# A decoder layer with a mixture of experts on eight cores: the experts' biases move from the gathered tiles to a matmul in the output stage, and loads and casts are moved with them

## The chip, the cores and the metric

One Trainium2 chip, 8 cores. Each core runs the same program on one of the 8 sequences of the input, with its own copy of the weights; the cores exchange nothing. The metric is the device time of the slowest core in microseconds (us), and the number given for a kernel is the median of its runs.

Engines are called by the names of the profile: PE does matmuls and transposes (PEld is its weight load, which overlaps), DVE, ACT and POOL do elementwise work, SP only issues transfers. A transfer is issued by one engine (SP, POOL or ACT) and carried out by 16 DMA engines that all queues share. POOL's queue is the only one that converts f32 to bf16 on the way ("cast") and the one that gathers rows by an index.

## The reference, cut to what matters

For every sequence x (2048 rows of 1024):

```python
xn = layernorm(x)
# attention branch
h = rms_norm(xn) * ln1
q, k = unit_norm(h @ Wq), unit_norm(h @ Wk)      # 16 heads of 64
v = h @ Wv
p = softmax(causal(scale * (q @ k.T + rel_bias[bucket])))
y = (p @ v) @ Wo + xn
z = relu((rms_norm(y) * ln2) @ W1) @ W2          # hidden size 4096
attn = z + y
# experts branch: 8 experts with weights and 2 null experts, top 2 of 10
g = softmax(xn @ gate_w.T + gate_b)
w, sel = top_k(g, 2); w = w * (sel < 8); w = w / sum(w)
ffn = sum_e combine[t, e] * (xn @ expert_w[e] + expert_b[e])
out = x + attn + ffn
```

`combine` is a 2048 x 8 matrix with at most two nonzero values in a row. Its product with `expert_b` (8 x 1024) is the part that the change computes in another place.

## The kernel before, in words

The kernel is written by hand, engine by engine: `sync_prog`, `pool_prog`, `pe_prog`, `act_prog` and `dve_prog` each list what one engine does, in the order in which it does it, and semaphores (`wait_ge`, `then_inc`) tie them together. An engine that waits holds up everything that stands behind the wait in its own list. Five stages follow each other on PE:

1. **Start.** x comes in 16 tiles of 128 rows. A tile is loaded by SP (L357, L358, L370, into two buffers `xt`), DVE takes its moments (`moments`, L1093), ACT the factors (`stats`, L927), DVE the normed rows (`rows`, L1102), PE turns them (`turn`, L628), ACT copies (`cols`, L941), DVE writes the columns `xT` (L1110). POOL issues the casting loads of Wq, Wk and Wv (L486), then for each tile writes the bf16 rows `xr` (L493), which SP stores (L366), and issues four casts of experts' weights (L497, 64 in all) into a scratch in DRAM. SP loads tile t once the `xr` of tile t-2 is there.
2. **Projections.** 96 units of 8 matmuls (L685, L691), 24 for each block of four tiles. The tables by which tokens are sorted to experts are computed by DVE between the last 20 units (`gate_...`, L1164 to L1292); 32 small matmuls behind the last unit (L720) give `idS`, the list of rows that each expert slot gathers.
3. **Attention** with experts between. 320 steps of scores (L745, L753), exponentials on ACT (L1019) and values and row sums (L766, L771). Between the steps PE works on 138 pieces of the experts (`part`, L776): 46 slots of 128 gathered rows, each with one piece of transposes (T) and two of matmuls (O). POOL gathers the rows `xg` (L505, two buffers), the expert's weights `wm` (L512) and the expert's bias rows `bm` (L517). DVE evacuates a piece (L1418, L1425), the latter adding `bm`. POOL also issues, one each 20 steps, the loads and casts of W1 and W2 for the last stage (L522, L527, L530), 1 MB each as written, and Wo.
4. **Output stage.** For each of 16 tiles: PE multiplies by Wo (L863), ACT makes `xnb`, the layernormed row tile, from a reloaded tile of x called `xo` (`y_xn`, L1023), DVE adds both to `yt` (`y_out`, L1443), ACT takes the norm's factor (`y_norm`, L1030), DVE writes the normed tile `y16` (`y_norm`, L1454), PE turns it (L847). POOL adds `yt` to `xo` (L588), SP stores the sum in a scratch (L421) and loads a later tile of x into the buffer that is free (`xo_load`, L395). There are four `xo` buffers; the first four loads are issued ahead of the stage.
5. **Hidden layer.** 2048 matmuls for W1 and W2 (L889, L906), and DVE adds stored sum, two gathered expert rows and the result (L1477, L1485).

What sets the order in stage 4 are these lists. DVE:

```python
        y_out(0)
        for t in range(NTT):
            if t + 1 < NTT:
                y_out(t + 1)
            y_norm(t)
```

and `y_out(t)` waits for tile t of Wo, for `xnb` of tile t and for POOL's sum of tile t-2. SP, in the iteration of tile t, waits for POOL's sum of tile t, stores it, and then loads x for tile t+2.

## Time and profile before

| what | us |
|---|---|
| median of 3 runs (1436.3 to 1441.31) | 1437.81 |
| the profiled execution | 1438.07 |
| its span on the slowest core (core 1) | 1436.5 |
| shortest span of a core (core 5) | 1406.5 |
| first matmul of a projection unit | 57.9 |
| first scores of the attention | 309.7 |
| first matmul of the output stage | 890.7 |
| first matmul with W1 | 984.3 |
| PE busy in the span | 1265.5 |
| DVE / ACT / POOL busy | 510.4 / 646.6 / 334.4 |

The profiled execution lies 1.57 us above its own span (work before the first and behind the last instruction) and 0.26 us above the median of the runs. In the 40 slices of the profile the 16 DMA engines are 90% busy or more from the first slice to the sixth, and 50 to 90% in the attention. TensorE's granted clock is full in most slices and 0.7 to 0.9 where PE has waited.

### The profile page before, as it was taken

How to read it: one execution, taken by the hardware profiler on the slowest of the kernel's cores; microseconds unless marked ns; L12 is line 12 of the kernel's file. 1: busy time of each engine (PE TensorE's matmuls, PEld its weight loads, DVE VectorE, ACT ScalarE, POOL GpSimd, SP SyncE). 2: the span in 40 equal slices, each digit the busy share in tenths (PEclk: the TensorE clock that was granted, in tenths of full speed). 3: DMA queues.
4: the chain of work that ended last, by engine and by line, in shares of the span. 5: the costliest groups of instructions: out<-in, count | busy, mean ns of one | idle time of the engine just before them, and what ended most of it. 6: DMA issues, size and time to landing. Idle time of an engine off the chain costs nothing.

```text
span 1436.5 us, 20806 instructions; the slowest of 8 cores (1406.5 to 1436.5 us)
## 1 busy us (share of the span) xinstructions
PE 1265.5 (88%) x7078; PEld 526.4 (37%) x7078; DVE 510.4 (36%) x588; ACT 646.6 (45%) x1172; POOL 334.4 (23%) x334
## 2 busy tenths in 40 slices
PE   1687999968999989988986999678999999999998
PEld 0343444422333333323332333333444444444443
DVE  2345454653444434523443443565112012002002
ACT  1373566526666756654754662565301300300310
POOL 7443433011222322323231220442101001001000
PEclk9999999979999999999998999899999999999999
DMA  8999998026778897898999785767314113213203
GB/s 155 180 139 143 141 150 115 11 80 163 214 197 225 210 230 171 227 204 194 236 193 205 185 178 171 272 241 266 105 53 152 32 44 121 70 43 119 74 30 103
DMA packets 59017, 216.98 MB, mean 151 GB/s; under 512 B 7010, under 2 KB 9114, under 8 KB 53796
## 3 DMA queue, kind: packets, MB, share of 16 engines
q0 software_dynamic: 33728, 131.09, 46.4%
q1 hardware_dynamic: 24804, 84.54, 17.4%
q8 instruction: 62, 1.02, 0.3%
q14 instruction: 39, 0.32, 0.1%
q10 hardware_dynamic: 384, 0.02, 0.0%
HBM read 212.45 MB, written 74.47 MB: 200 GB/s over the span
## 4 chain that ended last, share of the span: by engine, by line
PE 68%; DMA 14%; DVE 7%; issue 6%; ACT 3%; POOL 3%; ACTq 0%; DVEq 0%; SPq 0%; POOLq 0%
PE ps L906 15%; PE ps L889 15%; PE ps L796 9%; DMA xg<-xnscr,idS 7%; PE ps L766 5%; PE ps L691 5%; PE ps L745 5%; PE ps L771 3%; DMA xt<-x 2%; PE ps L753 2%; DMA xo<-x 2%; DVE yd L1407 2%; PE ps L685 2%; PE psh L793 1%; PE ps L634 1%
## 5 line engine op out<-in xcount | busy, mean ns | idle before, releaser
L1019 ACT ACTIVATE pt<-ps,fb 128x512 bf16<-128x512 f32 (+3 forms) x640 | 359.6, 620 | 209.5 <-PE ps L753 109.0
L796 PE MATMUL ps<-wm,xgt 128*128 128x512 bf16 x736 | 210.2, 389 | 17.3 <-DVE og L1425 9.7
L889 PE MATMUL ps<-yn,w1r 128*128 128x512 bf16 x1024 | 223.3, 381 | 0.0
L906 PE MATMUL ps<-w2r,h 128*128 128x512 bf16 x1024 | 221.7, 379 | 0.0
L1074 ACT ACTIVATE h<-ps 128x512 bf16<-128x512 f32 x128 | 76.3, 597 | 308.5 <-PE ps L889 308.5
L1425 DVE TENSOR_TENSOR og<-ps,bm 128x512 f32<-128x512 f32 x92 | 62.3, 678 | 236.8 <-PE ps L796 227.3
L889 PEld LDWEIGHTS ps<-yn,w1r 128*128 128x128 bf16 x1024 | 100.5, 98 | 121.1 <-issue 1.6
L906 PEld LDWEIGHTS ps<-w2r,h 128*128 128x128 bf16 x1024 | 100.2, 98 | 120.9
L766 PE MATMUL ps<-pt,vtl 128*64 128x512 bf16 (+3 forms) x640 | 122.3, 378 | 15.5 <-DVE yd L1407 13.8
L598 POOL DMA_INDIRECT gr<-ygscr,gix x32 | 30.7, 959 | 397.0 <-DVE ro L1477 387.3
L745 PE MATMUL ps<-q,k 64*128 64x512 bf16 (+3 forms) x640 | 117.3, 363 | 5.8 <-DVE idS L1372 3.5
L771 PE MATMUL ps<-pt,ones 128*64 128x512 bf16 (+3 forms) x640 | 115.4, 356 | 0.0
L1477 DVE SCALAR_TENSOR_TENSOR ro<-gr,wk,ro 128x1024 f32<-128x1024 f32 x32 | 41.1, 1285 | 206.8 <-DMA ro<-accscr 116.3
L1412 DVE RECIPROCAL yd<-yd 128x512 f32<-128x512 f32 x32 | 107.3, 3353 | 3.3
L493 POOL TENSOR_SCALAR xr<-xt,mv,rstd 128x1024 bf16<-128x1024 f32 x16 | 65.0, 4060 | 115.3 <-ACT rstd L939 115.2
L796 PEld LDWEIGHTS ps<-wm,xgt 128*128 128x128 bf16 x736 | 60.9, 99 | 80.2 <-issue 53.5
L505 POOL DMA_INDIRECT xg<-xnscr,idS x46 | 45.0, 979 | 168.2 <-PE psh L793 160.8
L766 PEld LDWEIGHTS ps<-pt,vtl 128*64 128x64 bf16 x640 | 36.2, 107 | 126.2 <-issue 120.2
L1485 DVE TENSOR_TENSOR ro<-ps,ro 128x1024 f32<-128x1024 f32 x16 | 19.5, 1220 | 175.5 <-PE ps L906 175.5
L745 PEld LDWEIGHTS ps<-q,k 64*128 64x128 bf16 x640 | 31.0, 93 | 122.4 <-issue 120.0
L512 POOL DMA_INDIRECT wm<-wescr,wix x23 | 22.6, 982 | 202.9 <-PE ps L796 125.7
L685 PE MATMUL ps<-wvS,xT 128*128 128x512 bf16 x256 | 64.5, 399 | 4.9 <-DVE q L1137 4.9
(179 smaller groups left out, 1298.7 us busy)
## 6 DMA issues: line engine op xcount, KB each, us to landing
ygscr<-og SPq DMA_DIRECT2D x46, 512.0 KB
wescr<-ew POOLq DMA_DIRECT2D x64, 256.0 KB, 31.4
xt<-x SPq DMA_DIRECT2D x16, 512.0 KB, 17.3
w2scr<-W POOLq DMA_DIRECT2D x8, 1024.0 KB
xo<-x SPq DMA_DIRECT2D x16, 512.0 KB, 5.7
accscr<-xo SPq DMA_DIRECT2D x16, 512.0 KB, 3.1
w2r<-w2scr SPq DMA_DIRECT2D x8, 1024.0 KB, 8.6
ro<-accscr SPq DMA_DIRECT2D x16, 512.0 KB, 3.2
```

Source lines behind the costliest of these rows:

```text
L493: e.tensor_scalar(xr[t % 2][:, :], xt[t % 2][:, :], mv[:, 2 * t:2 * t + 1], rstd[:, t:t + 1], ALU.subtract, ALU.mult).then_inc(pool_xr, 1)
L685: m = e.matmul(bank[:, 0:512], X[:, k * 512 + (c // 2) * 128:k * 512 + (c // 2 + 1) * 128], WV[:, k * D + (c % 2) * 512:k * D + (c % 2 + 1 ...
L691: m = e.matmul(bank[:, 0:512], W[:, k * D + c * 128:k * D + (c + 1) * 128], X[:, k * 512:(k + 1) * 512], start=(k == 0), stop=(k == 7))
L745: m = e.matmul(pb[2 * (n % 2) + j][:, q0:512], K16[c][64 * j:64 * j + 64, kt * 128:(kt + 1) * 128], Q16[c][64 * j:64 * j + 64, b * 512 + q ...
L766: e.matmul(pb[4][64 * j:64 * j + 64, q0:512], VtL[kt][:, c * 128 + 64 * j:c * 128 + 64 * j + 64], Pt[(2 * n + j) % 8][:, q0:512], start=(k ...
L771: m = e.matmul(pb[5][64 * j:64 * j + 64, q0:512], ones[:, 0:64], Pt[(2 * n + j) % 8][:, q0:512], start=(kt == 0), stop=(kt == 4 * b + 3))
L796: m = e.matmul(pb[6 + i % 2][:, 0:512], XGT[s % 2][:, k * 128:(k + 1) * 128], Wm[s // 2 % 2][:, k * D + hf * 512:k * D + (hf + 1) * 512], ...
L889: i = e.matmul(pb[FB[j % 4]][:, 0:512], W1R[:, k * HID + j * 128:k * HID + (j + 1) * 128], YN16[:, k * T + b * 512:k * T + (b + 1) * 512], ...
L906: i = e.matmul(pb[4 + (u % 2) * 2 + hf][:, 0:512], H16[hk][:, o * 128:(o + 1) * 128], W2R[hk // 4][:, hk % 4 * D + hf * 512:hk % 4 * D + ( ...
L1019: e.activation(Pt[u % 8][:, q0:512], pb[2 * (n % 2) + j][:, q0:512], AF.Exp, bias=fb[:, h:h + 1]).then_inc(act_exp, 1)
L1074: e.activation(H16[j][:, :], pb[FB[j % 4]][:, 0:512], AF.Relu).then_inc(act_h, 1)
L1412: e.reciprocal(yd[p][:, 512:1024], yd[p][:, 512:1024]).then_inc(dve_rc, 1)
```

## The change

- **Biases.** The gathers of bias rows go, and DVE's evacuation of an expert piece is a plain copy. Instead DVE builds a 2048 x 24 matrix `cwp` of combine weights (high part, low part and high part again, in bf16) and `EBt`, 24 rows of high and low parts of the biases; PE turns the first into `CWT` in the attention's steps 6 and 7. In the output stage PE multiplies both (`biases`, two matmuls a tile), and DVE adds the product to `xo` (`y_biases`, behind `y_norm`). POOL's sum waits for that.
- **Banks.** Wo's products use two pairs of PSUM banks in turn, not three.
- **Start.** x tiles 0 to 3 have a buffer each and are loaded at once. Wq's casts are issued near the beginning, Wk's and Wv's behind POOL's constants, with no wait for the x tiles. Experts' casts start with tile 4, 16 for three tiles.
- **One-hots.** The last `gate_places` and the 32 matmuls that give `idS` (now L847 of the changed kernel) move into the attention, the matmuls to step 5. Expert pieces start at step 16, not 12.
- **Attention.** Three buffers for gathered rows (they are asked for three slots ahead), six for exponentials. W1's and W2's casts are issued in quarters, one each 5 steps.
- **W2.** Half of it is no longer cast into a scratch in the attention: POOL loads it with a cast behind the output stage. SP loads the other half behind the output stage, no longer between its tiles.
- **Store of the experts' outputs.** The wait for the last of them moves from ACT (ahead of `xnb` of tile 0) to DVE (ahead of `yt` of tile 1), and the first four loads of `xo` go out two slots earlier.

```diff
...
-    first, behind = 12, 40
+    first, behind = 16, 40
...
-    xt = [at(f"xt{i}", (128, D), F32, (168 + 4 * i) * KB) for i in range(2)]
+    xt = [at(f"xt{i}", (128, D), F32, (168, 172, 152, 156)[i] * KB) for i in range(4)]
...
+        x_load(0)
+        x_load(1)
         e.dma_start(gwS[:, :], w_d["gw"][:, :]).then_inc(ld_c, 16)
         e.dma_start(EsS[:, :], w_d["E"][:, :]).then_inc(ld_c, 16)
+        x_load(2)
+        x_load(3)
         e.wait_ge(pool_set, NPSET)
...
-            if t < NTT:
+            if t < 4:
                 e.wait_ge(dve_xn, t - 1)
-                e.dma_start(xt[t % 2][:, :], x_d[t * 128:(t + 1) * 128, :]
-                            ).then_inc(ld_x[t % 2], 16)
+                x_load(t + 2)
+            if 6 <= t < NTT:
+                e.wait_ge(dve_xn, t - 1)
+                x_load(t)
             if t == 6:
...
+        e.wait_ge(dve_u, len(UNITS))
+        for i in range(3):
+            e.dma_start(EBf[8 * i:8 * i + 8, :], w_d["eb"][:, :]).then_inc(ld_eb, 16)
...
-            if i == P_O[NSL - 1, 0]:
+            if i == P_O[NSL - 3, 1]:
...
-            if t >= 8 and t % 2 == 0:
-                w2_load(t // 2 - 4)
...
+        w_load(WQ, "Wq", ld_wq)
...
-        e.wait_ge(ld_c, 16 * NCONST)
-        e.wait_ge(ld_x[0], 16)
-        e.wait_ge(ld_x[1], 16)
-        for i, nm in enumerate(("Wq", "Wk", "Wv")):
-            W, s = (WQ, WK, WV)[i], (ld_wq, ld_wk, ld_wv)[i]
-            for k in range(8):
-                e.dma_start(W[:, k * D:(k + 1) * D], w_d[nm][k * 128:(k + 1) * 128, :]
-                            ).then_inc(s, 16)
+        w_load(WK, "Wk", ld_wk)
...
-            for i in range(4 * t, 4 * t + 4):
+            for i in range(max(0, t - 4) * 16 // 3, max(0, t - 3) * 16 // 3):
...
-            if s >= 2:
-                e.wait_ge(pe_m, P_T[s - 2] + 1)
-            e.indirect_dma_start(XG[s % 2][:, :], None, xn_d[:, :],
+            if s >= 3:
...
-            if g >= 2:
-                e.wait_ge(dve_m, P_O[2 * g - 3, 1] + 1)
-            e.indirect_dma_start(Bm[g % 2][:, :], None, w_d["eb"][:, :],
-                                 bass.IndirectOffsetOnAxis(ap=bix[:, g:g + 1], axis=0)
-                                 ).then_inc(ld_bm[g % 2], 16)
...
+            if n % 5 == 0:
+                i = n // 5
+                if i < 12:
+                    w1_load(2 + i // 4, i % 4)
+                elif i < 28:
+                    w1_cast(i // 4 - 3, i % 4)
+                elif i < 44:
+                    w2_cast(i - 28)
...
-            e.wait_ge(ld_xo[t % 4], 16 * (t // 4 + 1))
-            e.wait_ge(act_xn, t + 1)
+            e.wait_ge(dve_xb, t + 1)
...
+        e.wait_ge(pe_b, NTT)
+        for i in range(4, 8):
+            w2_load(i)
...
+        def places():
+            e.wait_ge(dve_g, NG)
+            e.wait_ge(dve_vs, 2)
+            for t in range(2 * NTT):
+                m = e.matmul(pb[7][:, 0:2 * NSL],
+                             rB[t // NTT][:, t % NTT * 128:(t % NTT + 1) * 128],
+                             rA[t // NTT][:, t % NTT * 2 * NSL:(t % NTT + 1) * 2 * NSL],
+                             start=(t == 0), stop=(t == 2 * NTT - 1))
+            m.then_inc(pe_id, 1)
...
+            if n == 5:
+                places()
+            if n in (6, 7):
+                weights_turn(n - 6)
...
+        def biases(t):
+            if t >= 1:
+                e.wait_ge(dve_xb, t)
+            for hf in range(2):
+                i = e.matmul(pb[4 + hf][:, 0:512], CWT[:, t * 128:(t + 1) * 128],
+                             EBt[:, hf * 512:(hf + 1) * 512], start=True, stop=True)
+            i.then_inc(pe_b, 1)
...
-            if t == 2:
-                e.wait_ge(dve_yc, 32)
             if t == 12:
                 e.wait_ge(pool_y, 40)
-            if t >= 3:
-                e.wait_ge(dve_yt, t - 2)
+            if t >= 2:
+                e.wait_ge(dve_yt, t - 1)
...
+            if t == 1:
+                e.wait_ge(dve_yc, 32)
+            if t >= 1:
+                biases(t - 1)
+        biases(NTT - 1)
...
-            if n in (88, 90):
-                gate_rows((n - 88) // 2)
-            if n in (89, 91):
-                gate_places((n - 89) // 2)
+            if n in (88, 91):
+                gate_rows((n - 88) // 3)
+            if n == 90:
+                gate_places(0)
             if n == len(UNITS):
-                e.wait_ge(pe_id, 1)
...
+        for k in range(2):
+            e.wait_ge(dve_cwp, 1)
+            TT_(c3((ga, lg)[k], 8, NEXP), c3(oh[k], 8, NEXP),
+                A(wk[k], 0, [[NTT, 128], [1, NTT], [0, 8]]), ALU.mult).then_inc(dve_cwp, 1)
...
+        e.wait_ge(ld_eb, 48)
+        e.tensor_copy(EBt[:, :], EBf[:, :]).then_inc(dve_eb, 1)
+        e.wait_ge(dve_eb, 1)
+        TT_(EBf[:, :], EBf[:, :], EBt[:, :], ALU.subtract).then_inc(dve_eb, 1)
+        e.wait_ge(dve_eb, 2)
+        TS(EBf[:, :], EBf[:, :], lopart[0:24, :], None, ALU.mult).then_inc(dve_eb, 1)
+        e.wait_ge(dve_eb, 3)
+        STT(EBt[:, :], EBt[:, :], hipart[0:24, :], EBf[:, :], ALU.mult, ALU.add
+            ).then_inc(dve_eb, 1)
...
+        block_out(0)
+        e.wait_ge(pe_id, 1)
+        e.tensor_copy(idT[:, :], pb[7][:, NSL:2 * NSL]).then_inc(dve_id, 1)
+        e.wait_ge(dve_id, 1)
+        STT(idS[:, :], pb[7][:, 0:NSL], 128.0, idT[:, :], ALU.mult, ALU.add
+            ).then_inc(dve_id, 1)
+        for hf in range(2):
+            e.wait_ge(pe_cw, hf + 1)
...
+            if t == 1:
+                e.wait_ge(st_yg[0], 16 * ((NSL + 1) // 2))
+                e.wait_ge(st_yg[1], 16 * (NSL // 2))
+            e.tensor_tensor(yt[p][:, :], ps[:, p * 1024:(p + 1) * 1024],
                             xnb[p][:, :], ALU.add).then_inc(dve_yt, 1)
...
+        def y_biases(t):
+            e.wait_ge(pe_b, t + 1)
+            e.wait_ge(act_xn, t + 1)
+            e.wait_ge(ld_xo[t % 4], 16 * (t // 4 + 1))
+            e.tensor_tensor(xo[t % 4][:, :], ps[:, 2048:3072], xo[t % 4][:, :], ALU.add
+                            ).then_inc(dve_xb, 1)
...
             y_norm(t)
+            y_biases(t)
...
```

The order of DVE in the output stage before (`y_0`, `y_1` are the buffers of `y16`):

```order
L1425 TENSOR_TENSOR og_154<-ps,bm_145 128x512 x2
L1451 TENSOR_TENSOR yt_162<-ps,xnb_156 128x1024
L1451 TENSOR_TENSOR yt_163<-ps,xnb_157 128x1024
L1459 SCALAR_TENSOR_TENSOR y_0_164<-yt_162,r2c,ln2r 128x1024
L1451 TENSOR_TENSOR yt_162<-ps,xnb_156 128x1024
L1459 SCALAR_TENSOR_TENSOR y_1_165<-yt_163,r2c,ln2r 128x1024
```

and in the changed kernel, at the same place:

```order
L1546 TENSOR_TENSOR yt_166<-ps,xnb_160 128x1024
L1546 TENSOR_TENSOR yt_167<-ps,xnb_161 128x1024
L1554 SCALAR_TENSOR_TENSOR y_0_168<-yt_166,r2c,ln2r 128x1024
L1561 TENSOR_TENSOR xo_162<-ps,xo_162 128x1024
L1546 TENSOR_TENSOR yt_166<-ps,xnb_160 128x1024
L1554 SCALAR_TENSOR_TENSOR y_1_169<-yt_167,r2c,ln2r 128x1024
L1561 TENSOR_TENSOR xo_163<-ps,xo_163 128x1024
```

The new instruction (L1561) of tile t stands behind the `yt` of tile t+1 and the `y16` of tile t.

PE in the first steps of the attention, changed kernel (`vsum` is the sum of all values, `rA` and `rB` the one-hots, `cwp` the combine weights, `pt` the exponentials):

```order
L878 MATMUL ps<-iden_f,vsum 128x1 x8
L792 MATMUL ps<-pt_134,vtl_54 64x128
L792 MATMUL ps<-pt_135,vtl_54 64x128
L797 MATMUL ps<-pt_134,ones 64x128
L797 MATMUL ps<-pt_135,ones 64x128
L771 MATMUL ps<-q_0_43,k_0_67 128x512 x2
L847 MATMUL ps<-rA_120,rB_122 128x92 x16
L847 MATMUL ps<-rA_121,rB_123 128x92 x16
```

Before, the two rows of 16 one-hot matmuls (then L720) stood ahead of the first scores; now five steps of attention come first.

POOL in the first third of the attention before, and then the changed kernel at the same place:

```order
L527 DMA w1scr<-W 32x16384
L505 DMA xg_147<-xnscr,idS 128x1024
L606 TENSOR_TENSOR q_3_46<-yd_141 128x512
L512 DMA wm_149<-wescr,wix 128x8192
L517 DMA bm_145<-eb,bix 128x1024
L505 DMA xg_148<-xnscr,idS 128x1024
```

```order
L550 DMA w1scr<-W 128x1024
L533 DMA xg_150<-xnscr,idS 128x1024
L641 TENSOR_TENSOR q_3_46<-yd_141 128x512
L550 DMA w1scr<-W 128x1024
L540 DMA wm_153<-wescr,wix 128x8192
L555 DMA w2scr<-W 128x1024
L533 DMA xg_151<-xnscr,idS 128x1024
```

A gather of rows now has at most quarter casts directly ahead of it on the queue, and the gather of bias rows is gone.

## Rows read from the trace of the kernel before

**Rows 1.** Busy time of each engine by stage, core 1, with clock and DMA share

```profile
core 1: us, PE busy (x) PEld busy (x) DVE busy (x) ACT busy (x) POOL busy (x), PEclk, DMA share, GB/s
309.70:890.70 581.00, 519.46 (x3369) 181.65 (x3370) 238.24 (x219) 359.59 (x640) 147.57 (x156) 0.96 0.84 200
890.70:984.30 93.60, 69.75 (x370) 33.20 (x369) 56.21 (x30) 51.38 (x84) 39.43 (x15) 0.91 0.76 261
984.30:1436.50 452.20, 444.89 (x2067) 201.73 (x2064) 65.47 (x51) 83.68 (x141) 33.05 (x33) 0.99 0.27 87
```

**Rows 2.** Timeline of the start: start us, us, engine, line, what [idle before]

```profile
26.69 0.53 SPq L370 DMA_DIRECT2D xt<-x  x1
37.68 1.29 DVE L1097 BATCH_NORM_STATS2 bst<-xt 128x6 f32<-128x512 f32 x2 [18.73 <-DMA xt<-x]
57.88 5.71 PE L691 MATMUL ps<-xT,wqS 128*128 128x512 bf16 x16
```

**Rows 3.** Timeline of the first block's projections, tile 7 of x

```profile
85.95 2.03 SPq L370 DMA_DIRECT2D xt<-x  x1
110.52 1.29 DVE L1097 BATCH_NORM_STATS2 bst<-xt 128x6 f32<-128x512 f32 x2 [8.77 <-DMA xt<-x]
```

**Rows 4.** Timeline between the last projection and the first experts

```profile
303.14 2.61 PE L720 MATMUL ps<-rA,rB 128*128 128x92 bf16 x32 [3.14 <-DVE rB L1290]
309.70 0.61 PE L745 MATMUL ps<-q,k 64*128 64x512 bf16 x2 [3.52 <-DVE idS L1372]
323.70 0.62 PE L830 MATMUL ps<-iden_f,vsum 1*128 1x1 f32 x8 [0.27 <-DVE vsum L1396]
```

**Rows 5.** What PE waited for in core 1's attention: us, times, longest

```profile
PE psh L793 <- DMA xg<-xnscr,idS: 25.2, 5, 12.0
```

**Rows 6.** Core 5: the same wait, then two lines' durations (min/median/max), first and last start

```profile
PE psh L793 <- DMA xg<-xnscr,idS: 9.1, 2, 8.8
...
L745 PE MATMUL ps<-q,k x640: 226/386/606, 304.7 to 847.1; 64*128 64x512 bf16 x128, 64*128 64x256 bf16 x32
...
L863 PE MATMUL ps<-wo_r,q x256: 379/379/631, 862.1 to 950.4; 128*128 128x512 bf16 x128
```

**Rows 7.** Timeline of the output stage, core 1, from one sum of POOL on

```profile
951.97 2.34 POOL L588 TENSOR_TENSOR xo<-xo,yt 128x1024 f32<-128x1024 f32 x1 [4.96 <-DVE yt L1451]
...
954.79 0.38 SPq L395 DMA_DIRECT2D xo<-x  x1
...
960.62 1.24 ACT L1027 ACTIVATE xnb<-xo,nmr,rstd 128x1024 f32<-128x1024 f32 x1 [2.86 <-DMA xo<-x]
...
962.17 1.22 DVE L1451 TENSOR_TENSOR yt<-ps,xnb 128x1024 f32<-128x1024 f32 x1 [1.77 <-ACT xnb L1027]
...
963.66 2.35 POOL L588 TENSOR_TENSOR xo<-xo,yt 128x1024 f32<-128x1024 f32 x1 [4.34 <-DVE yt L1451]
963.76 3.33 DVE L1459 SCALAR_TENSOR_TENSOR y<-yt,r2c,ln2r 128x1024 bf16<-128x1024 f32 x1 [0.36 <-ACT r2c L1041]
```

**Rows 8.** The same stage where no load of W2 is under way

```profile
931.70 0.72 SPq L395 DMA_DIRECT2D xo<-x  x1
...
933.27 1.28 DVE L1459 SCALAR_TENSOR_TENSOR y<-yt,r2c,ln2r 128x1024 bf16<-128x1024 f32 x1
...
936.10 1.24 ACT L1027 ACTIVATE xnb<-xo,nmr,rstd 128x1024 f32<-128x1024 f32 x1 [2.37 <-DMA xo<-x]
```

**Rows 9.** The stage's two ends on the timeline

```profile
900.78 2.37 ACT L1027 ACTIVATE xnb<-xo,nmr,rstd 128x1024 f32<-128x1024 f32 x2 [23.98 <-DMA ygscr<-og]
...
984.27 3.62 PE L889 MATMUL ps<-yn,w1r 128*128 128x512 bf16 x16
...
990.46 0.98 PE L847 MATMUL psh<-iden_b,y 128*128 128x128 bf16 x8 [2.57 <-ACT yn L1046]
```

**Rows 10.** DMA issues: line, count, KB each, median us to landing

```profile
ro<-accscr SPq DMA_DIRECT2D x16, 512.0 KB, 3.2
```

More of the change, by code:

```diff
@@ L275, in build_nc @@
     pblk = at("pblk", (128, 1), F32, SU + 384)
-    Pt = [at(f"pt{i}", (128, 512), BF16, (128 + i) * KB) for i in range(8)]
+    Pt = [at(f"pt{i}", (128, 512), BF16, (128 + i) * KB) for i in range(6)]
     yd = [at(f"yd{i}", (128, 1024), F32, (136 + 4 * i) * KB) for i in range(2)]
@@ L281, in build_nc @@
     ln2r = at("ln2r", (128, D), F32, 196 * KB)
-    Bm = [at(f"bm{i}", (128, D), F32, (120 + 4 * i) * KB) for i in range(2)]
-    XG = [at(f"xg{i}", (128, D), BF16, (200 + 2 * i) * KB) for i in range(2)]
+    CWT = at("cwt", (24, T), BF16, 120 * KB)
+    EBt = at("ebt", (24, D), BF16, 124 * KB)
+    cwp = at("cwp", (128, NTT * 24), BF16, 126 * KB)
+    EBf = at("ebf", (24, D), F32, 188 * KB)
+    idT = at("idt", (128, NSL), F32, 127 * KB)
+    XG = [at(f"xg{i}", (128, D), BF16, (134, 200, 202)[i] * KB) for i in range(3)]
     Wm = [at(f"wm{i}", (128, 8 * D), BF16, (152 + 16 * i) * KB) for i in range(2)]
@@ L306, in build_nc @@
     ld_c = sem("ld_c")
-    ld_x = [sem(f"ld_x{i}") for i in range(2)]
+    ld_x = [sem(f"ld_x{i}") for i in range(4)]
     st_xr = [sem(f"st_xr{i}") for i in range(2)]
@@ L425, in sync_prog @@
                 xo_load(t + 2)
-        e.wait_ge(pe_wo, NTT)
-        for i in range(4, 8):
+        for i in range(4):
             w2_load(i)
@@ L540, in pool_prog @@
         e.wait_ge(dve_id, 2)
-        for s in range(2):
+        for s in range(3):
             xg_load(s)
@@ L1257, in gate_rows @@
             e.wait_ge(dve_g, n + 2)
[L1258 removed]
+            TR(gc(8 + k), c3(ga, 8, NEXP), AX.X, ALU.add).then_inc(dve_g, 1)
             e.wait_ge(dve_g, n + 3)
```

202 lines of the change are left out of this document (112 added, 90 removed).

## The prediction, made before the changed kernel was run

> **What bounds the kernel now.** I read the stage table first [rows 1]: from the first W1 matmul at 984.3 to the end PE is busy 444.9 of 452.2 us at a clock of 0.99, so nothing in the change can shorten that stage. The attention takes 581.0 us with PE busy 519.5, the output stage 93.6 with 69.8. The timeline of the start [rows 2] shows DVE idle 18.7 us for the third tile of x, and the first projection at 57.9. The end of the projections [rows 4] shows PE waiting for one-hots, doing 32 small matmuls, and waiting for `idS`. In the attention PE waits 25.2 us in five places for gathered rows [rows 5]. The output stage is bound by no engine but by a ring over `xo` buffers: POOL's sum of a tile ends at 954.31, SP issues the load of the tile after next at 954.79, ACT starts on it at 960.62, DVE's `yt` at 962.17, POOL's sum at 963.66 [rows 7]. From sum to sum that is 11.69 us for two tiles, 5.8 us a tile.
>
> **Start.** The third tile is now loaded at once. From its moments (37.68) to the first unit (57.88) took 20.2 us, and DVE was free for them at 18.95 [rows 2]; so the first unit could start at 39.2. Wq's casts, issued some 8 us earlier, now share the DMA engines with the x tiles: I add 3 and take 42, a gain of 16. The ends: 39 and 52 (the third tile then lands near 32, not far from before). The Trainium skill, page "DMA: Bandwidth & Descriptors", section "Queues, rings and completion order", says a DMA engine serves its queues in turn, packet by packet, so the x loads on SP's queue would not stand behind all of Wq on POOL's; no row here separates the two.
>
> **Tile 7.** Its load was issued at 85.95 and used at 110.52, after 8.8 us of idle DVE, which stalls PE in turn [rows 3]. The experts' casts ahead of it are now at most 10, not 24. It has 15.8 us before anyone waits; I take all 8.8, say 9. The ends: 9 and 0. Later tiles carry 5.3 casts instead of 4 each; see the rivals.
>
> **End of the projections.** 3.14 us of wait and 2.61 of matmuls go from before the attention; `idS` (3.52) is no longer waited for, but the last K must still be normed, which fills most of that gap [rows 4]. DVE also lags less behind PE in the last units. I take 8 together; the ends are 6 and 12. So the attention starts 33 us earlier, near 277.
>
> **Attention.** Core 5 shows what it costs with fewer late gathers: 862.1 - 304.7 = 557.4 us with 9.1 us of such waits [rows 6], against 581.0 with 25.2 on core 1 [rows 1, 5]. That is 23.6 us for 16.1 us of waits, 1.47 each (PE's clock falls after a stall too). With no waits: 557.4 - 13.3 = 544. A third buffer asks a slot earlier, and a gather has quarter casts, not 1 MB ones, directly ahead of it, and no bias rows. Added: 2.6 for the one-hots [rows 4]; 16 transposes, where 8 in the output stage took 0.98 at the lower clock [rows 9], so 1 to 2. DVE reaches `vsum` later, since the last one-hots and the ten new operations on `cwp` and `EBt` stand before it, and PE needs it 14.0 us after the first scores [rows 4]; it was in time by 0.3. The wait is between 0 and 6, I take 2. The first gathers wait for `idS` in step 6 and serve step 16: 0 to 3, I take 1. POOL issues 32 transfers more (quarters for whole ones) and 23 fewer (bias rows), and is busy 148 of 581 us [rows 1]; they hide there. The plain copy in place of the add costs DVE nothing. Sum 544 + 7 = 551, 30 less than core 1 now. The ends: 544 and 575 (the gathers stay late behind `wm`).
>
> **Output stage.** This is the large term, and it is a loss. `y_biases(t)` stands on DVE behind `y_out(t+1)` and `y_norm(t)`, and POOL's sum of t waits for it. `y_out(t+1)` waits for the load of x tile t+1, and SP issues that only behind POOL's sum of t-1. So the sum of t now follows from the sum of t-1: the ring closes once per tile, not once per two. Its length:
>
> - sum's end to issue of the load: 0.48 [rows 7]
> - issue to `xnb`'s start: 4.40 with no load of W2 under way [rows 8]; 5.83 with one [rows 7]. W2's loads leave this stage, so 4.40
> - `xnb`'s start to `y16`'s start, with `yt` beside it: 963.76 - 960.62 = 3.14 [rows 7]
> - `y16`: 1.28 with POOL idle [rows 8]
> - the new add: as `yt`, same shape, also from PSUM: 1.22 [rows 7]
> - to POOL's start 0.27, and its sum 2.35 [rows 7]
>
> Together 13.14 us a tile. `y16` took 3.33 beside POOL's sum, ending 1.1 us after it [rows 7], and 1.28 started before it [rows 8]; in the new ring POOL rests meanwhile. The Trainium skill, page "SBUF — State Buffer", section "SBUF: two separate sides", says DVE and GpSimd hold a shared pair of ports in turn and exclusively, for DVE with two inputs in SBUF; the trace agrees. If `y16` kept 3.33, the sum would be 25 us higher.
>
> The beginning: Wo's product of tile 1 is there 7.2 us after the stage's start (3.62 for 16 such matmuls [rows 9]). `yt` of tile 1 waits for the last store of experts' outputs, before 10.1 us after that start [rows 1, 9], now with the first `xo` loads out of its way; I take 8.0. Sum of tile 0: 8.0 + 1.22 + 1.28 + 1.22 + 0.27 + 2.35 = 14.3. The `yt` of a tile also waits for the sum two before it, so each next one takes the same 6.34 even with x at hand: tile 2 at 27.0. From there the loads are in the ring, 12 steps: tile 14 at 27.0 + 157.7 = 184.7. PE's last bias product waits for DVE's add of tile 14, 2.6 before that, and takes under 0.5: W1 starts 182.5 us after the stage's start. Before it was 93.6 and a hole of 2.57 behind it [rows 1, 9], 96.2. The loss is 86. PE's own 32 bias matmuls (0.23 each) are hidden in its waits. The ends: with loads as quick as those of the last stage (3.2, [rows 10], so 12.08 a tile) 74; with 5.83 a tile and the store at 10.1, 106.
>
> **Sum.** 1436.5 - 33 - 30 + 86 = 1459.5 of span, and 1.57 around it: 1461. The profiled execution is within 0.3 us of the median of the runs, so this is also the forecast for the median, against 1437.8. About 0.3% (4.3 us) is what a measurement of this kernel can tell from no change.
>
> **Rivals.**
>
> - *Transfers land as fast as they can (faster).* The DMA engines are relieved of bias rows, half of W2 and, at the start, of the casts. Then the output stage loses only 74, the attention starts 40 earlier (19 + 9 + 12, all upper ends) and takes 544 (37 gained): 1436.5 + 74 - 40 - 37 + 1.6 = 1435, not slower than now. It decides at the ring: with my gains of 63 upstream the break-even is a step of 11.2 us, with 77 it is 12.4. For it: 3.2 us for equal loads in the last stage. Against it: SP issues a store of 512 KB just ahead of each load in both places, and 4.4 us was the measured time here.
> - *Gathers stay late.* `wm` (2 MB) still stands ahead of `xg` on the queue, and core 1's longest wait was 12.0 [rows 5]. The attention then gains 10: 1481.
> - *The ring keeps its slow loads*: 5.83 a tile and the late store, 1461 + 20 = 1481. Against it: the W2 loads that explained them are gone.
> - *The start does not do what it says.* Wq delays the x tiles to a first unit at 52, and the denser casts from tile 4 on make two or three later tiles as late as tile 7 was: 10 + 9 lost, 1480.
>
> **Chances.** Forecast 0.48 (own range 1446 to 1474); fast transfers 0.17; late gathers 0.14; slow loads 0.12; start 0.09. The fast case lies near -0.2%: 0.10 of it I put below -0.3% and 0.07 within 0.3%, with 0.04 of the forecast's lower tail: faster 0.10, within 0.3% 0.11, slower 0.79. The range runs from 1437, which most of the fast case passes, to 1488.
>
> **What would show it.** In the changed kernel: the first unit near 42 and no long wait of DVE for x; first scores near 277; no wait of PE for `xg` beyond a few us; Wo to W1 182 us, with `xo<-x` on the chain of waits in every tile and POOL's sums 13 us apart. The forecast is wrong if those sums stand 11 us apart or less, or if the stage before W1 begins later than 840.

## The result, and the profile after

The changed kernel takes 1486.07 us in the median of 4 runs (1484.32 to 1486.54); the kernel before, run beside it, 1439.56. The ratio is 1.0322, with a 95% interval of 1.0296 to 1.0348: 3.2% slower, 46.5 us. The forecast was 23 us slower (1461, range 1437 to 1488). The sign is the forecast one, and so is the mechanism of the output stage, which makes the loss; the size is not: the loss came out twice as large. The profiled execution took 1484.32 us, with a span of 1482.7 on core 3.
Here is core 3 of the changed kernel by stage. The columns are those of [rows 1]: length, busy time of PE, PE's weight load, DVE, ACT and POOL with their instructions, granted clock, DMA share.

```profile
core 3: us, PE busy (x) PEld busy (x) DVE busy (x) ACT busy (x) POOL busy (x), PEclk, DMA share, GB/s
0.00:49.10 49.10, 16.55 (x113) 10.31 (x114) 18.81 (x39) 10.33 (x30) 32.37 (x56) 1.00 1.01 195
49.10:286.60 237.50, 211.11 (x1137) 97.30 (x1136) 125.71 (x239) 141.72 (x278) 83.48 (x76) 0.98 0.84 116
286.60:851.90 565.30, 521.23 (x3417) 183.30 (x3418) 250.60 (x241) 360.09 (x640) 145.00 (x165) 0.96 0.69 180
851.90:1032.50 180.60, 104.20 (x401) 40.64 (x400) 57.18 (x48) 57.13 (x94) 33.72 (x15) 0.73 0.29 102
1032.50:1482.70 450.20, 444.84 (x2065) 201.61 (x2064) 63.24 (x50) 78.23 (x130) 36.95 (x38) 0.99 0.33 96
```

Read against [rows 1] and the forecast of each stage:

| stage, us | before, core 1 | predicted | after, core 3 |
|---|---|---|---|
| to the first unit | 57.9 | 42 | 49.1 |
| projections, to the first scores | 251.8 | 234.7 | 237.5 |
| attention | 581.0 | 551 | 565.3 |
| Wo to W1 | 93.6 | 182.5 | 180.6 |
| W1 to the end | 452.2 | 449.3 | 450.2 |

(The forecast of the last row is that of the whole less the others; it leaves out the hole of 2.57 us [rows 9].)

Output stage: it doubled, PE is busy 104 of 181 us, and the granted clock fell to 0.73, where it was 0.91 (1 is 2.4 GHz, 0.5 the lower level of 1.2). On the timeline (start, length, engine, line, what, count, idle time before with its releaser) one turn of it, from one of POOL's sums to the next, looks like this:

```profile
913.25 1.22 DVE L1561 TENSOR_TENSOR xo<-ps,xo 128x1024 f32<-128x1024 f32 x1
...
914.62 2.34 POOL L619 TENSOR_TENSOR xo<-xo,yt 128x1024 f32<-128x1024 f32 x1 [10.84 <-DVE xo L1561]
...
917.49 0.37 SPq L424 DMA_DIRECT2D xo<-x  x1
921.80 1.24 ACT L1092 ACTIVATE xnb<-xo,nmr,rstd 128x1024 f32<-128x1024 f32 x1 [9.02 <-DMA xo<-x]
...
923.35 1.22 DVE L1546 TENSOR_TENSOR yt<-ps,xnb 128x1024 f32<-128x1024 f32 x1 [8.88 <-ACT xnb L1092]
...
924.93 1.28 DVE L1554 SCALAR_TENSOR_TENSOR y<-yt,r2c,ln2r 128x1024 bf16<-128x1024 f32 x1 [0.36 <-ACT r2c L1106]
...
926.13 1.22 DVE L1561 TENSOR_TENSOR xo<-ps,xo 128x1024 f32<-128x1024 f32 x1
...
927.50 2.34 POOL L619 TENSOR_TENSOR xo<-xo,yt 128x1024 f32<-128x1024 f32 x1 [10.54 <-DVE xo L1561]
...
930.32 0.38 SPq L424 DMA_DIRECT2D xo<-x  x1
```

From sum to sum it is 12.88 us for one tile (13.00 in the mean of the twelve such steps on this core); before it was 11.69 for two [rows 7]. Each row hangs on the one above it, through the load of x. `y16` (L1554) takes 1.28 us with POOL at rest, as assumed; the ports that the Trainium skill speaks of (page "SBUF — State Buffer", section "SBUF: two separate sides") cost nothing here.

Attention: these are the first of PE's waits on core 3 (what PE waited for: us, times, longest).

```profile
PE ps L822 <- DVE og L1502: 19.4, 9, 3.1
PE ps L792 <- DVE yd L1486: 13.5, 26, 0.9
```

The waits for gathered rows [rows 5] are gone on every core. In their place stands `og`, the evacuation of an expert piece, which was half of that in the kernel before (core 1):

```profile
PE ps L796 <- DVE og L1425: 9.7, 6, 2.2
```

Start: the small constants came late. The first row is from the kernel before (core 1), the three others from the changed one (core 3).

```profile
8.41 1.28 ACT L924 ACT_TABLE_LOAD   x1 [8.41 <-DMA gbB<-gb]
```

```profile
16.36 1.00 PE L654 MATMUL ps<-iden_f,gwS 10*128 10x10 f32 x8 [16.36 <-DMA gbB<-gb]
...
18.45 0.81 DVE L1171 TENSOR_SCALAR xn<-xt,mv,s2c 128x1024 f32<-128x1024 f32 x1 [10.39 <-ACT lnv L1002]
...
27.82 1.28 DVE L1161 BATCH_NORM_STATS2 bst<-xt 128x6 f32<-128x512 f32 x2
```

`gbB` is the last issued of seven small loads, which ACT and PE both wait for before they touch a tile. The seven share one semaphore, so the rows show when all of them had landed: 8 us later. DVE then waits 10.4 us for ACT at tile 0, but not for the third tile of x, which was the wait of [rows 2].

Projections: PE's wait for the normed rows of tile 7, here from the kernel before (core 1), is gone but for 0.6 us.

```profile
PE ps L634 <- DVE xn L1107: 8.6, 1, 8.6
```

In the changed kernel (core 3) DVE waits for tile 8 instead. The columns `xT` of tile 7 stand behind that wait in its list, and PE needs them:

```profile
107.56 1.29 DVE L1161 BATCH_NORM_STATS2 bst<-xt 128x6 f32<-128x512 f32 x2 [4.60 <-DMA xt<-x]
...
110.26 1.22 DVE L1181 TENSOR_TENSOR xT<-xf,ln1c 128x1024 bf16<-128x1024 f32 x1
...
111.62 1.86 PE L726 MATMUL ps<-xT,wqS 128*128 128x512 bf16 x4 [3.26 <-DVE xT L1181]
```

### The profile page after: what moved, and what is told of

The parts are those of the page before. It is cut to its first block, busy times and chain, and to the rows that moved or that the text cites. A ratio compares the mean times of both kernels' runs of the same rounds, so it can differ in the third digit from the quotient of the medians.

```text
span 1482.7 us, 20891 instructions; the slowest of 8 cores (1471.8 to 1482.7 us)
## 1 busy us (share of the span) xinstructions
PE 1297.9 (88%) x7126; PEld 533.2 (36%) x7126; DVE 515.5 (35%) x615; ACT 647.5 (44%) x1172; POOL 331.5 (22%) x349
## 4 chain that ended last, share of the span: by engine, by line
PE 71%; DVE 8%; issue 7%; DMA 6%; ACT 4%; POOL 3%; ACTq 0%; DVEq 0%; SPq 0%; POOLq 0%
PE ps L954 15%; PE ps L972 15%; PE ps L822 11%; PE ps L792 6%; PE ps L771 6%; PE ps L726 6%; PE ps L797 4%; DMA xo<-x 3%; PE ps L779 3%; DVE yd L1486 2%; POOL xo L619 2%; PE ps L720 2%; PE psh L819 1%; DVE xo L1561 1%; DMA xt<-x 1%
## 5 line engine op out<-in xcount | busy, mean ns | idle before, releaser
L1502 DVE COPY og<-ps 128x512 f32<-128x512 f32 x92 | 62.1, 676 | 233.4 <-PE ps L822 233.2
L923 PE MATMUL ps<-wo_r,q 128*128 128x512 bf16 x256 | 78.2, 474 | 0.0
L1092 ACT ACTIVATE xnb<-xo,nmr,rstd 128x1024 f32<-128x1024 f32 x16 | 19.7, 1239 | 128.0 <-DMA xo<-x 113.2
L619 POOL TENSOR_TENSOR xo<-xo,yt 128x1024 f32<-128x1024 f32 x16 | 37.5, 2342 | 155.5 <-DVE xo L1561 155.5
## 6 DMA issues: line engine op xcount, KB each, us to landing
xt<-x SPq DMA_DIRECT2D x16, 512.0 KB, 15.8
```

The costliest lines, as they stand in the source:

```text
L619: e.tensor_tensor(xo[t % 4][:, :], xo[t % 4][:, :], yt[t % 2][:, :], ALU.add).then_inc(pool_r, 1)
L923: i = e.matmul(pb[(t % 2) * 2 + hf][:, 0:512], Q16[k][:, t * 128:(t + 1) * 128], WoR[:, k * D + hf * 512:k * D + (hf + 1) * 512], start=(k ...
```

## The experiments

In each comparison below the attention and the other stages are means over the eight cores of the profiled execution, worked out from the first matmul of each stage on each core; so is PE's wait for `xg` (gathered rows) and `og` inside the attention. They are steadier than one core: in the changed kernel the attention is 559 to 566 us by core. Ratios are to the kernel before, run on the same chip, with 95% intervals. "Ring" names the first experiment, on which most others are built.

| kernel | ratio | span | first unit | projections | attention | Wo to W1 | rest | xg | og |
|---|---|---|---|---|---|---|---|---|---|
| before | 1 | 1423.1 | 58.9 | 248.5 | 573.5 | 91.8 | 450.3 | 20.6 | 10.9 |
| changed | 1.0322 (1.0296 to 1.0348) | 1478.4 | 49.1 | 235.4 | 562.6 | 180.9 | 450.2 | 0.0 | 20.2 |
| ring | 0.9783 (0.9754 to 0.9812) | 1396.8 | 49.4 | 236.7 | 563.5 | 97.6 | 449.6 | 0.0 | 20.2 |
| ring_start | 0.9746 (0.9723 to 0.9769) | 1392.7 | 45.6 | 236.7 | 563.2 | 98.1 | 449.1 | 0.0 | 20.2 |
| ring_start2 | 0.9737 (0.9697 to 0.9777) | 1391.5 | 41.8 | 238.8 | 563.2 | 98.0 | 449.7 | 0.0 | 20.2 |
| before_first16 | 1.0023 (1.0006 to 1.0039) | 1431.5 | 59.1 | 247.1 | 582.8 | 93.2 | 449.2 | 24.0 | 16.7 |
| ring_first12 | 0.9691 (0.9657 to 0.9724) | 1385.4 | 49.2 | 235.6 | 554.4 | 97.0 | 449.2 | 0.0 | 11.0 |
| ring_rc | 0.9586 (0.9546 to 0.9627) | 1369.5 | 49.4 | 234.4 | 540.3 | 96.9 | 448.6 | 0.0 | 6.5 |
| before_rc, cores 4 to 7 | 0.9952 (0.9929 to 0.9974) | 1418.6 | 59.1 | 248.4 | 567.6 | 92.2 | 451.3 | 28.4 | 0.6 |
| before_xg3 | 0.9955 (0.9930 to 0.9981) | 1416.7 | 59.0 | 248.1 | 564.7 | 95.3 | 449.5 | 4.8 | 9.3 |
| before_quarters | 0.9969 (0.9946 to 0.9991) | 1417.5 | 59.1 | 247.7 | 566.8 | 93.9 | 450.0 | 12.1 | 9.8 |
| ring_xg2 | 0.9767 (0.9736 to 0.9797) | 1396.9 | 49.8 | 235.3 | 564.3 | 97.8 | 449.8 | 0.2 | 20.0 |
| best16 | 0.9553 (0.9536 to 0.9570) | 1366.8 | 41.8 | 239.3 | 540.0 | 97.4 | 448.3 | 0.0 | 6.6 |
| best12 | 0.9514 (0.9491 to 0.9537) | 1361.5 | 42.3 | 237.8 | 534.4 | 98.2 | 448.9 | 0.0 | 0.9 |

A ratio goes by the slowest of eight cores, and which core that is changes from execution to execution. In the mean of the eight cores over all executions that the ratios use, against the kernel before on the same chip, before_first16 is 8.1 us longer, and before_xg3 is 7.1, before_quarters 4.4 and before_rc 10.0 us shorter.

**1. The order that closes the ring.** The changed kernel with two lists reordered, nothing else:

```diff
         for t in range(NTT):
+            y_biases(t)
             if t + 1 < NTT:
                 y_out(t + 1)
             y_norm(t)
-            y_biases(t)
...
             i.then_inc(pe_wo, 1)
+            if t == 0:
+                e.wait_ge(dve_yc, 32)
+            biases(t)
...
-            if t == 1:
-                e.wait_ge(dve_yc, 32)
-            if t >= 1:
-                biases(t - 1)
-        biases(NTT - 1)
```

> The changed kernel with one edit: on DVE the add of the bias product of tile t stands ahead of the yt of tile t+1, and on PE the bias matmuls of tile t directly behind Wo's product of t. The arithmetic is the same. Theory (the order closes the xo ring once per tile): POOL's sums stand 11.5 to 12 us apart for two tiles instead of 12.9 for one, the stage from Wo to W1 takes 96 to 105 us instead of 180.6, and the whole 1400 to 1411 us, 76 to 85 less than the changed kernel. Rival (the added work itself, 16 adds of 1.22 us on DVE and slower y16 beside POOL, is what costs): the stage stays above 130 us and the whole above 1435. The start and the attention should not move (49.1 and 565 us).

Measured: 97.6 us for the stage instead of 180.9, and a ratio of 0.9783 instead of 1.0322; the whole took 1403.5 to 1405.8 us in the three executions that the ratio uses. The work is the same, so the order alone cost 83 us. POOL's sums on core 7 (slowest):

```profile
899.93 2.35 POOL L619 TENSOR_TENSOR xo<-xo,yt 128x1024 f32<-128x1024 f32 x1 [7.39 <-DVE xo L1559]
...
901.13 2.23 DVE L1552 SCALAR_TENSOR_TENSOR y<-yt,r2c,ln2r 128x1024 bf16<-128x1024 f32 x1 [0.21 <-ACT r2c L1104]
...
904.64 2.34 POOL L619 TENSOR_TENSOR xo<-xo,yt 128x1024 f32<-128x1024 f32 x1 [2.36 <-DVE xo L1559]
...
913.19 2.36 POOL L619 TENSOR_TENSOR xo<-xo,yt 128x1024 f32<-128x1024 f32 x1 [6.21 <-DVE xo L1559]
...
917.91 2.35 POOL L619 TENSOR_TENSOR xo<-xo,yt 128x1024 f32<-128x1024 f32 x1 [2.36 <-DVE xo L1559]
```

Two sums stand close together and then a load follows: 13.26 us for two tiles, where I had expected 11.5 to 12. With that order the stage is about 6 us longer than before (97.6 against 91.8): the net of the bias work that the change puts in and the loads of W2 that it takes out. `y16` now runs beside POOL again and takes 2.23 us.

**2. The start.** Here POOL waits for the small loads before it issues Wq's casts; the four x tiles stay at once.

```diff
+        e.wait_ge(ld_c, 16 * NCONST)
         w_load(WQ, "Wq", ld_wq)
```

> As the kernel of the run before, and POOL waits for the seven small constants before it issues Wq's casts; the four tiles of x are still loaded at once. Theory (the constants stood behind Wq's casts, landing at 16.3 us where they landed at 8.4 before, and everything up to the first unit is 8 us late for it): constants land near 8.5, first unit near 42, the whole 6 to 8 us less than the run before. Rival (the work on DVE and ACT behind tile 2, or Wq itself, which is now issued 7 us later, sets the first unit): first unit at 48 or later and less than 2 us between the two runs.

Half of it came: the first unit at 45.6 instead of 49.4, and the whole 0.4% less, with intervals that overlap. The small loads landed at 11.4, not at 8.4, since something else still delays them by 3 us; the two more tiles of x are the likely cause, which no run isolates. The edit also holds back what stands behind Wq in POOL's list, its constants and the casts of Wk and Wv, and DVE waits 1.85 us for the constants. PE's first work and DVE's wait on core 3:

```profile
11.46 0.99 PE L655 MATMUL ps<-iden_f,gwS 10*128 10x10 f32 x8 [11.46 <-DMA gbB<-gb]
...
19.71 0.29 DVE L1364 TENSOR_SCALAR blk<-s2i,pblk 128x128 bf16<-128x128 f32 x1 [1.85 <-POOL bas L514]
```

So the second version puts POOL's constants first and also takes the waits for the small loads out of the way of tiles 0 and 1:

```diff
-        w_load(WQ, "Wq", ld_wq)
...
+        e.wait_ge(ld_c, 16 * NCONST)
+        w_load(WQ, "Wq", ld_wq)
         w_load(WK, "Wk", ld_wk)
...
-        e.wait_ge(ld_c, 16 * NCONST)
-        e.activation(scale16[:, 1:2], scale16[:, 0:1], AF.Abs).then_inc(act_set, 1)
...
             cols(t, 0)
             cols(t, 1)
+            if t == 0:
+                e.wait_ge(ld_c, 16 * NCONST)
+                e.activation(scale16[:, 1:2], scale16[:, 0:1], AF.Abs).then_inc(act_set, 1)
...
             turn(t, 0)
             turn(t, 1)
+            if t == 0:
+                small()
```

`small` holds the ten matmuls on the constants with which PE's list began.

> The run ring with another start: POOL issues Wq's casts behind its constants and behind the arrival of the seven small loads (with Wk's and Wv's after them), ACT takes the factors of tiles 0 and 1 and the first copies before it waits for the small loads, and PE turns tile 0 before it works on the small ones. Theory (every step up to the moments of tile 2 hangs on the small loads; from these moments to the first unit it is 21 us in all kernels so far): moments of tile 2 at 16 to 20 us, first unit at 37 to 41, the whole 9 to 12 less than the run ring. Rival (Wq, issued some 10 us later, is then late): PE waits for Wq and the first unit stays at 45 or later.

On its timeline, core 3:

```profile
20.81 1.28 DVE L1164 BATCH_NORM_STATS2 bst<-xt 128x6 f32<-128x512 f32 x2
...
42.33 3.19 PE L728 MATMUL ps<-xT,wqS 128*128 128x512 bf16 x7
```

The mechanism holds: the third tile's moments are 7 us earlier than in the changed kernel, the first unit is 7.6 earlier than in ring, and from the one to the other it is 21.5 us, where it was 21.3 in the changed kernel and 20.2 in the one before. The gain in the whole is smaller than expected: the projections took 2.1 us more than in ring, and the mean span fell by 5.3. PE's wait for the columns `xT` of tile 7, behind DVE's wait for tile 8, grew from 1.4 to 3.3 us in the mean of the cores; that is most of the 2.1. The rival, that Wq would be late, is out: nothing waits for it.

**3. Where the expert pieces start.** The edit is one number, once undone in ring and once put alone into the kernel before.

```diff
-    first, behind = 12, 40
+    first, behind = 16, 40
```

> The kernel before with the expert pieces starting at step 16 instead of 12, nothing else. Theory (the new places of the pieces put evacuations behind DVE's reciprocals: PE's wait for og was 9.7 us in 6 places before and 19.4 in 9 in the changed kernel): the og wait rises to 17 to 21 us and the attention grows by 5 to 12 us if the waits for gathered rows stay. Rival (the og wait grew since gathers no longer delayed the pieces): og stays near 10 us while the xg waits are there, and the attention within 3 us of before.

> The kernel of the run ring (the changed kernel with the bias add put ahead of the next yt) with the expert pieces starting at step 12 again instead of 16. Theory (the new places of the pieces cost the attention about 9 us: putting step 16 into the kernel before lengthened its attention from 573.5 to 582.8 in the mean of eight cores): PE's wait for og falls from 20.2 us to about 11, the attention from 563.5 to 553 to 556 in the mean, the whole by 8 to 10 us to about 1396. Rival (in the changed kernel idS comes only after step 6, so an earlier start waits for the first gathered rows; and the four steps given back hardly matter): xg waits of 4 to 8 us come up and the attention stays at 560 to 565.

Both say 9 us: +9.3 in the attention of the kernel before, -9.1 in ring. The wait for `og` goes with it, 10.9 to 16.7 and 20.2 to 11.0, while that for `xgt` (the evacuation of a transposed piece) moves the other way, 7.4 to 3.2 and 3.2 to 6.8. PE's busy time changes with them, since its clock does: 515.2 to 519.0 and 518.6 to 514.4. In ring all that, with `yd` (+1.1), adds up to 8.7 of the 9.1 us. In the kernel before it comes, with `xg` (+3.4) and `yd` (-2.2), to 6.6 of the 9.3, and PE's wait for exponentials (`pt`, 0.9 to 3.1) is most of the rest. The whole moves by +0.2% and -0.9%, the mean of the cores over all executions by +8.1 and -11.2 us. How the place can matter is seen on the timeline of the changed kernel, core 3, at the end of a block of the attention:

```profile
404.60 1.22 DVE L1486 COPY yd<-ps 128x1024 f32<-128x1024 f32 x1 [2.27 <-PE ps L797]
404.68 0.82 PE L822 MATMUL ps<-wm,xgt 128*128 128x512 bf16 x3
...
405.93 3.35 DVE L1491 RECIPROCAL yd<-yd 128x512 f32<-128x512 f32 x1
...
409.20 0.63 DVE L1502 COPY og<-ps 128x512 f32<-128x512 f32 x1
...
410.18 0.81 PE L822 MATMUL ps<-wm,xgt 128*128 128x512 bf16 x3 [1.95 <-DVE og L1502]
```

The piece is finished at 405, while DVE is in the copy of the block. Its evacuation waits for the copy and for the 3.35 us of the reciprocal, and PE cannot begin the next piece but one without its bank. Which blocks are hit depends on where pieces end, so a shift by four steps can change it. How much of the 9 us is the reciprocal's is what experiments 4 and 6 tell.

**4. The reciprocal in halves.** If that reading is right, the reciprocal need not be in the way at all:

```diff
-            e.reciprocal(yd[p][:, 512:1024], yd[p][:, 512:1024]).then_inc(dve_rc, 1)
+            e.reciprocal(yd[p][:, 512:768], yd[p][:, 512:768]).then_inc(dve_rc, 1)
+            late.append(n)
...
+        def late_half():
+            if late:
+                p = late.pop() % 2
+                e.reciprocal(yd[p][:, 768:1024], yd[p][:, 768:1024]).then_inc(dve_rc, 1)
...
                 piece_out(done)
                 done += 1
+                late_half()
```

If no piece follows, the second half comes two steps later; POOL waits for both.

> The run ring with DVE's reciprocal of a finished block (512 columns, 3.35 us) cut into two halves, the second behind the next evacuation of an expert piece. Theory (the og waits, 20.2 us on each core, are pieces whose evacuation stands behind the copy and the reciprocal): og falls to 8 to 12 us and the attention from 563.5 to 550 to 557. Rival (the evacuation stands behind the copy of the block, or PE gives its time back later in other waits): og falls by less than 4, or yd's wait of 14.2 us grows by as much, and the attention stays within 3 us.

```profile
392.93 1.23 DVE L1484 COPY yd<-ps 128x1024 f32<-128x1024 f32 x1 [2.27 <-PE ps L797]
394.25 1.75 DVE L1489 RECIPROCAL yd<-yd 128x256 f32<-128x256 f32 x1
395.92 0.63 DVE L1508 COPY og<-ps 128x512 f32<-128x512 f32 x1
396.47 1.74 DVE L1497 RECIPROCAL yd<-yd 128x256 f32<-128x256 f32 x1
```

The same block on DVE, core 3: the evacuation begins 3.0 us after the block's copy began, not 4.6. The attention went to 540.3, more than the upper end of what I had expected: 23.2 us for 13.7 us of waits. The ratio is 0.9586. That is 1.7 us per us of wait. The rest is in PE's busy time, which fell by 8.7 us in the attention (518.6 to 509.9) for the same matmuls, as the mean granted clock of the attention rose from 0.965 to 0.980.

In the kernel before, the same edit:

> The kernel before with DVE's reciprocal of a finished block in two halves, the second behind the next evacuation of a piece, nothing else. In the changed kernel this took 13.7 us off the og waits and 23 off the attention. Theory (the evacuations' price is that of PE's wait times some 1.5, whatever the cause of the wait, and the places of the pieces decide how many are hit): og falls from 10.9 to 3 to 6 us, the attention by 8 to 14 to about 562, if the xg waits stay at 20. Rival (the xg waits absorb what is gained, since the gathers do not come earlier): xg rises by as much as og falls and the attention changes by less than 4.

On cores 4 to 7 of the profiled execution `og` fell from 11.2 to 0.6, `xg` rose from 19.2 to 28.4, and the attention fell by 3.0 (570.6 to 567.6). That is what the rival says: the wait moved to the gathers. But it is four cores of one execution, and `xg` varies from core to core by more than that (9.1 to 27.6 us in the kernel before, 20.9 to 39.1 on these four). In the mean of the eight cores over the eight executions that the ratio uses the edit gained 10.0 us in the whole, as much as the theory's 8 to 14 in the attention. So that a faster evacuation only moves the wait while the gathers are late is not shown; those executions have no profile that would tell where the 10 us lie.

```profile
PE psh L793 <- DMA xg<-xnscr,idS: 27.2, 7, 9.3
...
PE ps L796 <- DVE og L1433: 0.6, 1, 0.6
```

(Core 5, which had 9.1 us in 2 waits before [rows 6].)

**5. What made the gathers timely.** Three edits apart: a third buffer in the kernel before (with six exponentials), quarter casts in the kernel before, and the third buffer taken out of ring.

```diff
-    XG = [at(f"xg{i}", (128, D), BF16, (200 + 2 * i) * KB) for i in range(2)]
+    XG = [at(f"xg{i}", (128, D), BF16, (134, 200, 202)[i] * KB) for i in range(3)]
...
-            if s >= 2:
-                e.wait_ge(pe_m, P_T[s - 2] + 1)
+            if s >= 3:
+                e.wait_ge(pe_m, P_T[s - 3] + 1)
```

> The kernel before with a third buffer for gathered rows (asked for three slots ahead) and six instead of eight buffers for exponentials, nothing else. Theory of the prediction (each us of wait for gathered rows costs the attention 1.47 us): the waits for xg fall from 25 us to under 10 on the slowest core and its attention from 581 to about 559, the whole to about 1416. Rival (a wait costs no more than itself, and part of it is taken up by the wait for other buffers): 565 to 570 and the whole 1422 to 1430. If the waits stay, wm's gathers ahead on the queue and not the buffers made them.

```diff
-            if n % 20 == 10:
-                i = n // 20
-                if i < 3:
-                    w1_load(2 + i)
...
+            if n % 5 == 0:
+                i = n // 5
+                if i < 12:
+                    w1_load(2 + i // 4, i % 4)
```

> The kernel before with the loads and casts of W1 and W2 in quarters, one each 5 steps (all of W2 still cast in the attention), nothing else: two buffers for gathered rows and the gathers of bias rows stay. Theory A (casts of 1 MB directly ahead of a gather on POOL's queue made the gathers late): xg waits fall from 20.6 us in the mean of the cores to under 5, as with two buffers in the changed kernel, and the attention from 573.5 to 553 to 560. Theory B (the gathers of bias rows, which are absent in the changed kernel, made them late): xg waits of 12 to 20 us stay and the attention is within 6 us of 573.5. In between: both have a part.

> The run ring with two buffers for gathered rows instead of three (asked for two slots ahead), all else kept: six exponentials, W1's and W2's casts in quarters, no gathers of bias rows. Theory A (the third buffer is what removed the waits, as it took 20.6 to 4.8 us in the kernel before): xg waits of 10 to 20 us come back and the attention grows by 9 to 20 us. Theory B (quarter casts and the missing bias rows alone make the gathers timely): under 4 us of xg waits and an attention within 3 us of 563.5.

The third buffer alone took `xg` from 20.6 to 4.8, but 5.0 us of wait for the experts' weights came up, which there had been none of, and the attention gained 8.8. The slowest core (7):

```profile
PE ps L796 <- DMA wm<-wescr,wix: 9.3, 2, 5.1
```

Its attention took 569.5 us and the profiled execution 1428.06, where the prediction's 1.47 us per us of wait gave 559 and 1416. The rival, that a wait costs no more than itself and part of it goes into other waits (565 to 570 and 1422 to 1430), is the one that held. Quarter casts alone took `xg` to 12.1 and gained 6.7, so of the two theories on them neither is right alone. In ring the third buffer is idle: without it `xg` is 0.2 us and nothing else moves. Quarter casts and the missing gathers of bias rows, together with the half of W2 that is no longer cast there, do it without a third buffer. Which of the last two supplies what the quarters leave, no run tells.

**6. All together.** Ring, the second start, and the reciprocal in halves; then also step 12.

> All three mends on the changed kernel: the bias add ahead of the next yt, the reciprocal in two halves, and the start in which nothing but what uses them waits for the small loads. Pieces start at step 16. If the gains add (output stage -83, attention -23, first unit -7.5): about 1478.4 - 83 - 23 - 6 = 1366 in the mean of the spans, 1372 to 1375 for the slowest core. If they do not add, the projections give the earlier start back, as they gave back 2 of 7.6 us in ring_start2.

> As best16 with the pieces starting at step 12. Theory (the cost of step 16 was that it put more evacuations behind the reciprocals, 16 blocks against 15 by the order of the steps, and with longer reciprocals ahead of them): with halved reciprocals the difference of 9 us shrinks to under 4 either way. Rival (step 12 is worth 9 us for another reason, such as the density of the pieces): again 8 to 10 us faster than best16.

The gains add: 1366.8 in the mean, as forecast. Step 12 still helps by 5.6 us in the attention, between the two expectations: 0.4% in the ratio, and `og` is all but gone (6.6 to 0.9). So the long reciprocal is a part of what step 16 costs, some 3.5 of 9.1 us; the rest stays with halved reciprocals and goes with `og` too. best12 takes 1368.2 us in the median of the four executions that its ratio uses, a ratio of 0.9514 (0.9491 to 0.9537): 4.9% faster than the kernel before and 7.8% faster than the changed one (0.9514 / 1.0322). Its attention on core 5:

```profile
283.60:818.10 534.50, 507.11 (x3416) 181.27 (x3417) 252.00 (x273) 360.22 (x640) 144.89 (x165) 0.99 0.73 191
```

The columns are those of [rows 1], where the clock of the attention is 0.96. In the mean of the cores PE is busy 506.4 us there, against 515.2 in the kernel before, although it does more.

## Why the prediction was right in sign and short by half

The slowest core's span is 1482.7, the forecast of it was 1459.5. The gap of 23.2 us is +7.1 at the start, +2.8 in the projections, +14.3 in the attention, -1.9 in the output stage and +0.9 in the last one. Three gains were counted too high. The time lies above the forecast's own range (to 1474) and above every rival's (1480, 1481). It is inside the stated range only because that reaches to 1488, for which the prediction names no case: that is luck. Of the rival on the start only a piece happened: a later tile of x is late in place of tile 7.

- **Output stage: right.** The step was forecast at 13.14 us and measured at 12.88, 13.00 in the mean of twelve; from the load's issue to `xnb` 4.40 against 4.31; W1 182.5 after Wo against 180.6. The rival of slow ring loads (5.83) did not happen, and that of fast ones (3.2) neither. The loads of x in that stage and of the stored sums in the last one differ on the page as they had to (the median from issue to landing is the last number):

```profile
xo<-x SPq DMA_DIRECT2D x16, 512.0 KB, 4.3
...
ro<-accscr SPq DMA_DIRECT2D x16, 512.0 KB, 3.3
```

  That the order and not the added work makes the loss is shown by experiment 1.
- **Start: the step "I add 3" failed.** It priced Wq's casts as a burden on the tiles of x and forgot the seven small loads, which ACT and PE wait for first. They had landed at 16.4 instead of 8.4. The chain of waits of the changed kernel names them as its first long link:

```profile
3.33 12.90 DMA gbB<-gb
```

  Experiments ring_start and ring_start2 gave 3.8 and 7.6 us back, the latter by no longer waiting for them. The rule that I quoted from the Trainium skill, page "DMA: Bandwidth & Descriptors", section "Queues, rings and completion order", was about the tiles of x, and for them it held: tile 0 was 1.0 us later (6.46 against 5.47), and DVE never waited for the third. That the same turn-taking is what holds up the many small packets of the constants would fit, and is not shown.
- **Tile 7: the step "I take all 8.8" failed in part, as a third of the wait moved on to tile 8. End of the projections: near.** The stage fell by 14.3 us against 17. PE's wait for tile 7's rows went from 8.6 to 0.6, where I took 9. At the end 3.1 us of wait and 2.6 of matmuls went as forecast, the wait for `q` fell by 1.2 and the last wait (now for V, 3.42) by 0.1: 7.0 against 8. But DVE now waits 4.6 us for tile 8, and PE 3.3 behind it, where it waited 0.3 for `xT` before. SP issues that load only at 100.82, once POOL's `xr` of tile 6 is written, 2.1 us before DVE is free for it; how much the casts beside it add to its 6.7 us, no run isolates. The other 2.2 us are PE's: it is busy 211.1 us instead of 215.9, of which 2.6 are the matmuls that moved, at a granted clock of 0.98 instead of 0.94.
- **Attention: two steps failed.** The larger: the start of the pieces at step 16 was given no price of its own, only "1" for the first gathers. It costs 9 us (experiment 3), most of it in later evacuations, some of these behind DVE's reciprocal. I had named what the plain copy costs DVE and not what stands ahead of it. The smaller: the price of a us of wait, 1.47, came from two cores. Over all eight cores of the same profile the slope of the attention's time on the `xg` wait is 1.30, and the line meets zero wait at 546.7, not 544. With the 7 us of added work that makes 553.7; ring_first12, where `og` is as before and `xg` zero, measured 554.4. Adding the 9.1 gives 562.8 for the mean of the cores, against 562.6; core 3 lies 2.7 above the mean. The sum fits, but it is not shown: where the wait was taken away in the kernel before itself, a us of it was worth 0.56 (before_xg3, 8.8 us for 15.8) and 0.79 (before_quarters, 6.7 for 8.5), and the line puts before_xg3 at 552.9, where 564.7 was measured. Why the changed kernel gained more from the same wait stays open.
- **Gathers: the outcome was right** (no `xg` wait at all), the reason given first was not: the third buffer does nothing in this kernel (ring_xg2).

The sign of the whole hung on one step, and that one was computed by following a ring through three engines' lists. The rest was short by 23 us mostly because small edits (the early Wq, the quicker tile 7, step 16) were each costed from the wait they remove and not from the wait that they make.
